# Graph layer: order of the keys' halves, seeds and next-tile halves in the key/value stage

## What was changed

In tiles 2 to 9 of the first half ScalarE takes the keys' halves and the next key seed before the halves of tile t+2, and VectorE takes the keys' low half before normalising and counting, where a tile is prepared. The value units of tiles 0 and 1 are seeded by ScalarE, as later units are, in place of VectorE's addition of the bias, and VectorE's list ahead of the loop is put in another order.

```diff
@@ -671,10 +671,10 @@
             transposes(0, 0)
             node_unit(0, 0, proj[0], S["kv_full"], fresh_x=True, fresh_w=True, next_x=(1, 1))
             node_unit(0, 1, proj[1], S["kv_full"], fresh_x=True)
-            pe.wait_ge(S["kv_low"], 1)
-            node_unit(1, 0, proj[0], S["kv_full"], fresh_w=True)
-            pe.wait_ge(S["kv_low"], 2)
-            node_unit(1, 1, proj[1], S["kv_full"])
+            pe.wait_ge(S["kv_seed"], 1)
+            node_unit(1, 0, proj[0], S["kv_full"], fresh_w=True, seeded=True)
+            pe.wait_ge(S["kv_seed"], 2)
+            node_unit(1, 1, proj[1], S["kv_full"], seeded=True)
 
 
             pe.wait_ge(S["edges_ready"], 1)
@@ -692,7 +692,7 @@
                 s = T * h + t
                 fixed = isinstance(t, int)
                 beside_k, beside_v = kv_halves(h, t, kv_groups(h, t, par))
-                pe.wait_ge(S["kv_seed"], 2 * s - 3)
+                pe.wait_ge(S["kv_seed"], 2 * s - 1)
                 if h == 0:
                     pe.wait_ge(S[f"xT_in{par}"], 32 * t2)
                 node_unit(2 * h, t, proj[0], S["kv_full"], beside_k, fresh_w=(h == 1 and fixed and t == 0), seeded=True)
@@ -702,7 +702,7 @@
                     kv_product(0, T - 1, 1)
                 else:
                     kv_product(h, t - 1, 1 - par)
-                pe.wait_ge(S["kv_seed"], 2 * s - 2)
+                pe.wait_ge(S["kv_seed"], 2 * s)
                 node_unit(2 * h + 1, t, proj[1], S["kv_full"], beside_v, fresh_w=(h == 1 and fixed and t == 0), seeded=True)
 
             kv_tiles(pe, tile)
@@ -1014,11 +1014,21 @@
                     act.wait_ge(SG["gw_lo"], 5)
                 act.activation(g_w[name][:, :, 0, :], g_raw[raw_at], ACT.Copy, scale=W_UP).then_inc(SG["gw_hi"], 1)
 
-            def first_high(s, j):
-
-                act.wait_ge(S["kv_bias"], 2 * j + s + 1)
-                o = (k_half, v_half)[j][s][0]
-                act.activation(o, in_heads(proj[s]), (ACT.Relu, ACT.Copy)[j]).then_inc(S["kv_hi"], 1)
+            def first_high(s):
+
+                act.wait_ge(S["kv_bias"], s + 1)
+                act.activation(k_half[s][0], in_heads(proj[s]), ACT.Relu).then_inc(S["kv_hi"], 1)
+
+            def first_v_high(s):
+
+                act.wait_ge(S["kv_full"], s + 3)
+                act.activation(v_half[s][0], in_heads(proj[s]), ACT.Copy, scale=1.0 / (X_UP * W_UP)).then_inc(S["kv_hi"], 1)
+
+            def first_seed(n, o, bias):
+
+                act.wait_ge(S["kv_low"], n)
+                act.wait_ge(S["bias_in"], 48)
+                act.activation(o[:, :], bias[:, 0:HALF], ACT.Copy, scale=X_UP * W_UP).then_inc(S["kv_seed"], 1)
 
 
             def k_high(s, par):
@@ -1046,17 +1056,16 @@
             weight_high(1, 0)
             xT_high(1)
             weight_high(1, 1)
-            first_high(0, 0)
-            first_high(1, 0)
+            first_high(0)
+            first_seed(1, proj[0], bv_b)
+            first_high(1)
+            first_seed(2, proj[1], bv_b)
             half_high(2, 0, 1)
-            first_high(0, 1)
-            act.wait_ge(S["kv_low"], 3)
-            act.wait_ge(S["bias_in"], 48)
-            act.activation(proj[0][:, :], bk_b[:, 0:HALF], ACT.Copy, scale=X_UP * W_UP).then_inc(S["kv_seed"], 1)
-            first_high(1, 1)
+            first_v_high(0)
+            first_seed(3, proj[0], bk_b)
+            first_v_high(1)
+            first_seed(4, proj[1], bv_b)
             half_high(3, 1, 1)
-            act.wait_ge(S["kv_low"], 4)
-            act.activation(proj[1][:, :], bv_b[:, 0:HALF], ACT.Copy, scale=X_UP * W_UP).then_inc(S["kv_seed"], 1)
 
             def one_hot_src(g, i):
 
@@ -1087,13 +1096,13 @@
                 s = T * h + t
                 last = fixed and s == 2 * T - 1
                 next_half = 1 if fixed and t == T - 1 else h
+                k_high(s, par)
+                if not last:
+                    seed(s + 1, next_half, 0)
                 if h == 0 and not first_counts and not (fixed and t >= T - 2):
                     half_high(t + 2, par, t2 + 1)
-                k_high(s, par)
                 if i:
                     weight_high(i, 0)
-                if not last:
-                    seed(s + 1, next_half, 0)
                 for g in beside_v[:-1]:
                     after_group(*g)
                 if first_counts:
@@ -1362,18 +1371,18 @@
                     dve.wait_ge(SG["w_sum"], 3)
                 dve.tensor_tensor(g_raw[o], g_raw[minuend], g_raw[subtrahend], ALU.subtract).then_inc(SG["w_sum"], 1)
 
-            def first_bias(s, j):
-
-                dve.wait_ge(S["kv_full"], 2 * j + s + 1)
+            def first_bias(s):
+
+                dve.wait_ge(S["kv_full"], s + 1)
                 dve.wait_ge(S["bias_in"], 48)
-                dve.scalar_tensor_tensor(proj[s][:, :], proj[s][:, :], 1.0 / (X_UP * W_UP), (bk_b, bv_b)[j][:, 0:HALF],
+                dve.scalar_tensor_tensor(proj[s][:, :], proj[s][:, :], 1.0 / (X_UP * W_UP), bk_b[:, 0:HALF],
                                          ALU.mult, ALU.add).then_inc(S["kv_bias"], 1)
 
             def first_low(s, j):
 
                 dve.wait_ge(S["kv_hi"], 2 * j + s + 1)
                 high, low = (k_half, v_half)[j][s]
-                scalar, op = ((0.0, ALU.max), (1.0, ALU.mult))[j]
+                scalar, op = ((0.0, ALU.max), (1.0 / (X_UP * W_UP), ALU.mult))[j]
                 dve.scalar_tensor_tensor(low, in_heads(proj[s]), scalar, high, op, ALU.subtract).then_inc(S["kv_low"], 1)
 
 
@@ -1413,13 +1422,13 @@
             weight_low(0, 1)
             xT_low(1)
             weight_low(1, 0)
-            first_bias(0, 0)
-            deviation(2, 0, 1)
+            first_bias(0)
             first_low(0, 0)
             weight_low(1, 1)
-            first_bias(1, 0)
+            first_bias(1)
+            deviation(2, 0, 1)
+            first_low(1, 0)
             normalise(2, 0)
-            first_low(1, 0)
 
             dve.wait_ge(S["edges_in"], 64)
             dst_i, src_i, tile_i = e_dst.bitcast(I32), e_src.bitcast(I32), e_tmp.bitcast(I32)
@@ -1427,6 +1436,7 @@
             step(dve.tensor_reduce(e_min[:, 0:3], dst_i, AX.X, ALU.min))
             step(dve.tensor_reduce(e_span[:, 0:3], dst_i, AX.X, ALU.max))
             half_low(2, 0)
+            first_low(0, 1)
             step(dve.tensor_tensor(e_span[:, 0:3], e_span[:, 0:3], e_min[:, 0:3], ALU.subtract))
             step(dve.tensor_tensor(e_dst, dst_i, lowest, ALU.subtract))
             step(dve.tensor_scalar(tile_i, src_i, 7, None, ALU.logical_shift_right))
@@ -1434,12 +1444,9 @@
             step(dve.tensor_scalar(tile_i, src_i, P - 1, None, ALU.bitwise_and))
             step(dve.tensor_copy(e_src, tile_i))
             dve.nop().then_inc(S["edges_ready"], 1)
-            first_bias(0, 1)
             deviation(3, 1, 1)
-            first_low(0, 1)
-            first_bias(1, 1)
+            first_low(1, 1)
             normalise(3, 1)
-            first_low(1, 1)
             dve.wait_ge(S["counts_diag"], T)
             dve.wait_ge(S["consts"], 3)
             by_node = counts[:, :].rearrange("p (n s) -> p n s", s=T)
@@ -1493,15 +1500,15 @@
                     return
                 if ahead:
                     deviation(t + 2, par, t2 + 1)
-                for g in beside_k[:-1]:
-                    count(*g)
-                if ahead:
+                    k_low(s, par)
                     normalise(t + 2, par)
-                for g in beside_k[-1:]:
-                    count(*g)
-                k_low(s, par)
-                if ahead:
+                    for g in beside_k:
+                        count(*g)
                     half_low(t + 2, par)
+                else:
+                    for g in beside_k:
+                        count(*g)
+                    k_low(s, par)
                 if i:
                     weight_low(i, 0)
                 for g in beside_v:
```

## The computation

```python
xn = _layernorm(x, axis=-1)
x = x + _L0_gnn_ref(xn, edge_index, W, b) + _L0_mix_ref(xn[None], Wq, bq, Wk, bk, Wv, bv, Wo, bo)[0]
x = x + _L0_ffn_ref(_layernorm(x, axis=-1)[None], ...)[0]
# in _L0_mix_ref, per head:
q = relu(split_heads(x @ Wq + bq))
k = relu(split_heads(x @ Wk + bk))
v = split_heads(x @ Wv + bv)
context = einsum('bhld,bhkd->bhlk', q, k) / (l * DH)
attn = einsum('bhlk,bhkd->bhld', context, v)
```

## Where the time went without the edit

| | us |
|---|---|
| three runs, median | 719.57 (719.45 to 720.3) |
| profiled execution | 720.02, span 718.2 |
| busy in the span: TensorE / VectorE / ScalarE / GpSimd | 693.8 / 555.0 / 275.6 / 346.4 |
| a seed, ScalarE L1040, mean | 0.601 |
| a source one-hot on ScalarE, L1063 and L1066, means | 0.392 and 0.401 |
| keys' ReLU L1027 and high half L1030, at 60.67 us | 0.58 and 0.60 |
| counting group's additions L1470, four at 59.59 us; one-hot L1457 | 1.52; 0.65 |
| normalising L1317, at 58.86 us | 0.81 |

### Its profile

One profiled execution on the slowest core, in us unless ns is written; L12 is line 12 of the kernel. 1 busy time (PEld: TensorE's weight loads), 2 busy tenths in 40 slices (PEclk: granted clock), 3 DMA queues, 4 the chain that ended last, 5 costly groups with the idle time before them and its releaser, 6 DMA issues.

```text
span 718.2 us, 11738 instructions
## 1 busy us (share of the span) xinstructions
PE 693.8 (97%) x3800; PEld 350.3 (49%) x3800; DVE 555.0 (77%) x1042; ACT 275.6 (38%) x468; POOL 346.4 (48%) x442
## 2 busy tenths in 40 slices
PE   5998999999999999999999999999999999999996
PEld 3444444444555544566654444444444444446752
DVE  7878777888666788887897765869877779765766
ACT  5144546675554556556323334430000000004641
POOL 3775757988666778874346440011111111113317
PEclk9999999999999999999999999999999999999999
DMA  9825321565000000000000005053422122100707
GB/s 345 258 60 117 79 61 32 174 217 195 0 0 0 1 1 1 1 1 1 1 1 0 1 1 209 26 176 67 111 70 57 57 74 61 35 12 1 118 1 285
DMA packets 52804, 52.28 MB, mean 73 GB/s; under 512 B 36514, under 2 KB 37546, under 8 KB 52752
## 3 DMA queue, kind: packets, MB, share of 16 engines
q1 hardware_dynamic: 52752, 51.61, 24.2%
HBM read 37.96 MB, written 5.12 MB: 60 GB/s over the span
## 4 chain that ended last, share of the span: by engine, by line
PE 74%; DVE 8%; issue 6%; POOL 4%; DMA 3%; SPq 2%; ACT 1%; POOLq 1%; DVEq 1%; ACTq 0%
PE bank L722 14%; PE bank L891 13%; PE bank L767 13%; PE bank L646 13%; PE bank L834 12%; PE bank L939 3%; DVE counts L1470 2%; POOL hot_src L504 2%; DVE mem L1338 2%; PE bank L968 2%; PE bank L628 2%; PE bank L826 1%; DMA mem<-in_x 1%; POOLq L502 1%; DMA mem<-in_L_mix_bo 1%
## 5 line engine op out<-in xcount | busy, mean ns | idle before, releaser
L646 PE MATMUL bank<-mem 128*128 128x512 f16 x960 | 223.1, 380 | 4.8 <-ACT bank L1040 2.5
L504 POOL TENSOR_SCALAR hot_src<-iota_p,src_col 125x128 bf16<-125x128 bf16 x252 | 190.6, 771 | 14.5 <-issue 14.5
L646 PEld LDWEIGHTS bank<-mem 128*128 128x128 f16 (+1 forms) x960 | 89.4, 98 | 102.2 <-issue 5.5
L1470 DVE TENSOR_TENSOR counts<-bank,counts 128x120 f32 x328 | 92.3, 282 | 46.5 <-PE bank L628 8.3
L891 PE MATMUL bank<-mem 128*128 128x512 f16 (+1 forms) x504 | 105.5, 369 | 0.0
L722 PE MATMUL bank<-mem 128*128 128x512 f16 (+2 forms) x576 | 105.1, 339 | 0.0
L767 PE MATMUL bank<-mem 128*128 128x512 f16 x420 | 92.3, 379 | 0.0
L834 PE MATMUL bank<-mem 128*128 128x512 f16 x400 | 88.0, 379 | 0.6 <-DVE mem L1792 0.6
L891 PEld LDWEIGHTS bank<-mem 128*128 128x128 f16 x504 | 49.3, 98 | 53.7 <-issue 0.3
L722 PEld LDWEIGHTS bank<-mem 128*128 128x128 f16 (+1 forms) x576 | 55.3, 98 | 41.2
L587 POOL TENSOR_TENSOR cols<-cols 128x1 f32<-128x1 f32 x10 | 5.5, 555 | 138.9 <-DVE cols L1819 138.9
(11 more groups left out here) (192 smaller groups left out, 872.8 us busy)
## 6 DMA issues: line engine op xcount, KB each, us to landing
mem<-in_x SPq DMA_DIRECT2D x18, 512.0 KB, 3.9
out_x<-mem SPq DMA_DIRECT2D x9, 512.0 KB
mem<-in_L_mix_Wk SPq DMA_DIRECT2D x4, 1024.0 KB, 9.4
mem<-in_L_mix_Wv SPq DMA_DIRECT2D x4, 1024.0 KB, 8.5
mem<-in_L_mix_Wq SPq DMA_DIRECT2D x4, 1024.0 KB, 5.1
mem<-in_L_gnn_W SPq DMA_DIRECT2D x4, 1024.0 KB, 8.0
mem<-in_L_mix_Wo SPq DMA_DIRECT2D x4, 1024.0 KB, 6.2
mem<-in_L_ffn_w_down SPq DMA_DIRECT2D x4, 352.0 KB, 3.0
```

What stands on the lines that cost most here:

```text
L504: pool.tensor_scalar(hot_src[0:EC, i, c, :], iota_p[0:EC, :], src_col[0:EC, i, c:c + 1], None, ALU.is_equal).then_inc(S["hot_src_ready"], 1)
L646: last = pe.matmul(o[:, :], xT[:, a * K + k, bass.ds(t * P, P)], w16[i][:, k, b, :], start=(at == 0 and not seeded), stop=(at == len(parts ...
L1470: dve.tensor_tensor(window, agg[i][:, k * WC:(k + 1) * WC], window, ALU.add).then_inc(S["adj_added"], 1)
```

## Timing with the edit

New time over old: 1.0112, so slower.

The changed kernel takes 727.92 us (727.18 to 728.59, four runs) against 719.6 us of the kernel before in the same comparison: 8.3 us slower, ratio 1.0112 (95% interval 1.01 to 1.0124). The profiled execution took 727.76 us, its span is 725.9 us.

What follows compares the result with a forecast made beforehand. TensorE was taken as the bound in the key/value stage, with short stalls; 1.1 us at the start and about 0.9 us once in tiles 3 to 7, together 2.0 us, gave 717.5 us, range 716.5 to 718.9.

Steps and rivals of the forecast that it cites:

- the change frees the key seed: Tiles 3 to 7: TensorE's five waits for a key seed, 2.5 us in all, look gained.
- The closing step: After the key/value stage: what follows keeps TensorE busy, so the 2.0 us gained together reach the end.
- The way to slower: Count moved behind the keys lengthens the ring 0.6 us in five tiles, start gives its gain back: about 721.6 us; slower 0.05.
- a longer ring in tiles 3 to 7: Keys' and values' low halves, 12.39 us a round before: 0.6 us longer in five tiles, 3.0 us, in the slower case.
- a freed seed gives one gain and not 0.5 us in each tile: Tiles 3 to 7: ring only changes links, 12.3 us a tile as before; TensorE waits for third group's destination one-hot instead.
- The gain forecast there: Tiles 3 to 7: about 0.9 us gained, once.
- The start: First key/value units: 1.30 us wait goes, part of the gain perhaps given back at the second, 1.01 us stall; counted 1.1 us.
- the edge steps: VectorE at the start, started no earlier; with tile 2's transposed loads may give part back where the 1.01 us stall stood.

## Review

### Why the prediction was wrong

**The main cause.** 717.5 us was forecast and 727.92 measured. In ScalarE's list the next key seed (the scaled bias written into the keys' bank for the next tile) was moved not only ahead of the halves of node tile t+2, as the description of the change has it, but by the same two lines also ahead of the weight's high half, in the four tiles that split weights. The seed waits for VectorE's low half of the keys, so VectorE, which needs the weight's high half right behind that, waited 2.50 us in each of the four tiles: 10.0 us against 1.1 before. With these lines alone put back the changed kernel took 719.03 us against 719.8 before; with these lines alone moved in the kernel before it took 728.99 us.

**The step that failed.** The prediction said of the tile order that "the change frees the key seed" and followed it through tiles 3 to 7 only. It named what moves behind the keys there, and did not ask what the seed now stands ahead of in tiles 8 and 9 of the first half and 0 and 1 of the second, where no next tile is prepared and the diff still changes the order. The trace of before has the price: in three of these tiles VectorE comes from the keys' low half to the weight's without a wait, in the fourth it waits 1.1 us; with seed (0.60 us) and weight high half (1.90 us) between the two it must wait 2.5 us in all four.

**The closing step failed with it.** "Since what follows keeps TensorE busy, it reaches the end" took a busy TensorE for a stage that only TensorE limits. In the weight tiles VectorE had hardly any slack: busy for 10.82 us of the 12 us from 135 to 147 us, with TensorE waiting for its counts. With the seed moved in one of these tiles only, a wait of 2.50 us on VectorE put TensorE back by 2.45 us at full clock, and the kernel was slower by 2.2 us in that execution and by 3.2 us in the median (ratio 1.0044, 1.0027 to 1.0061).

**The way to slower was priced for another mechanism.** It was 721.6 us, for a longer ring in tiles 3 to 7: there the values' low half on VectorE, seed and key halves on ScalarE, and the keys' low half on VectorE wait for each other in turn, once round in a tile. That ring did not grow. The keys' low half comes 3.22 us behind the values' (3.4 had been worked out) and the next values' 8.99 us behind that (8.9), 12.21 us a round, where 12.3 had been worked out and rounds of 12.2 to 12.4 stood before. VectorE's timeline of the changed kernel:

```profile
94.48 0.69 DVE L1393 TENSOR_TENSOR mem<-bank,mem 128x512 f16<-128x512 f32 x1 [0.85 <-ACT mem L1040]
...
103.48 0.68 DVE L1399 SCALAR_TENSOR_TENSOR mem<-bank,mem 128x512 f16<-128x512 f32 x1
...
106.70 0.69 DVE L1393 TENSOR_TENSOR mem<-bank,mem 128x512 f16<-128x512 f32 x1 [0.85 <-ACT mem L1040]
...
115.69 0.68 DVE L1399 SCALAR_TENSOR_TENSOR mem<-bank,mem 128x512 f16<-128x512 f32 x1
```

**Tiles 3 to 7 held.** The argument that a freed seed gives one gain and not 0.5 us in each tile was right: the seed waits of 2.5 us in five tiles are gone, and four new waits for the destination one-hot, 2.0 us, stand in their place. One of them in TensorE's timeline of the changed kernel, on the third group of the tile, as had been said:

```profile
98.30 0.38 PE L628 MATMUL bank<-hot_dst,hot_src 125*128 125x120 bf16 x4 [0.48 <-DVE hot_dst L1464]
```

The gain forecast there was 0.9 us, once. Between the third counting group of tile 3 and the first of tile 4 TensorE's lead over the kernel before grew from 0.28 to 1.23 us, 0.95 us in one step, and at the first groups of tiles 5 to 8 it was 1.07 to 1.34 us. With the weight half put back the same step is 0.95 us again; with the start alone there is none (0.90 and 0.89 us). How much of it reaches the end is not measured closely: the kernel took 719.03 us with the weight half put back and 719.52 us with the start alone.

**The start was sized too high.** 1.1 us was counted from two waits, 1.30 us for the first key unit's low half and 1.01 us for the seed ahead of tile 2; the start alone made no difference that can be measured (ratio 1.0001, 0.9991 to 1.0011). Both waits went: TensorE ran through the four first units without a gap. But it then waited 1.23 us for the edge steps on VectorE, and 0.98 in place of 0.70 us at the product in tile 3. TensorE's timeline of the changed kernel:

```profile
16.33 17.43 PE L646 MATMUL bank<-mem 128*128 128x512 f16 x80
35.00 0.37 PE L684 MATMUL bank<-ident,mem 128*125 128x128 f32 x1 [1.23 <-DVEq L1446]
...
36.69 5.35 PE L646 MATMUL bank<-mem 128*128 128x512 f16 x24
```

The prediction had named the edge steps as what might give part back; the part was larger. And the 1.30 us were those of one execution: with the start left as it was, two other kernels show the same wait at 1.12 and 0.50 us. VectorE goes on from the load of node tile 2 at 21.56 to 21.78 us in all three; the wait is shorter where TensorE's first units began later (16.43 us against 15.84). Tile 2 began at 37.03 to 37.25 us in these three traces and at 36.08 to 37.16 us in the three with the new start, 0.5 us earlier on average. The edge steps began at 28.5 us as before, but were over at 34.9 and not at 33.4 us: the low half of the first value unit (0.68 us) now stands among them, and one of them took 0.9 us longer (last section).

**The clock was not the cause.** In the changed kernel the granted clock fell behind the two longest stalls of TensorE, 2.96 and 3.16 us. Stretches of its profile (us; TensorE busy, granted clock, DMA share, GB/s):

```profile
140.00:143.00 3.00, 1.73 (x9) 0.81 0.84 287
143.00:146.00 3.00, 3.00 (x14) 0.62 0.19 68
...
167.00:170.00 3.00, 0.15 (x2) 0.86 1.00 366
170.00:173.00 3.00, 3.00 (x12) 0.57 0.03 12
```

It is the lower of the clock's two levels, 1.2 and not 2.4 GHz, with stretches that mix both: twelve matmuls that take 2.76 us took 4.44 and 3.91 us there. But the fall came behind the stalls. With the seed moved in one tile the profiled execution lost 2.0 us of span (720.2 against 718.2) at a clock of 1.00 throughout that stretch. With the seed moved in all four in the kernel before, the clock fell behind the first long stall only and stayed at 1.00 behind the second, of 3.00 us, and that execution still took 728.38 us. In the changed kernel the first slow stretch cost nothing that shows, as TensorE came early to a later count all the same:

```profile
155.52 0.37 PE L628 MATMUL bank<-hot_dst,hot_src 125*128 125x120 bf16 x4 [0.95 <-DVE counts L1477]
```

Behind the second TensorE's lag went from 7.27 to 7.66 us, so the slow matmuls hold about 0.4 of the 8.3 us in this trace (an estimate from these starts).

### What to carry to other kernels

An instruction that is moved ahead in an engine's list takes its wait with it: read the new list from that place down, in every kind of tile that runs the same code, and ask of each instruction that now stands behind it who needs it next. Here that was 0.60 us of work with a wait for VectorE, put ahead of 1.90 us that VectorE itself needed. Where two engines already follow each other in a ring, freeing one link moves the wait to the next and gains once, not in every tile. A wait that ends with a load is not a constant of the kernel: the same one was 0.50, 1.12 and 1.30 us here, so it is sized from more than one trace.

### What the runs showed of the hardware

An operation on VectorE took 1.26 us in place of 0.36 when it fell beside a clearing of memory on GpSimd. It is one of the edge steps, 128 x 375 int32 with a constant. VectorE in the changed kernel:

```profile
31.68 0.55 DVE L1441 TENSOR_TENSOR mem<-mem,cols 128x375 f32<-128x375 int32 x1
32.26 1.26 DVE L1442 TENSOR_SCALAR mem<-mem 128x375 int32<-128x375 int32 x1
33.55 0.55 DVE L1443 SCALAR_TENSOR_TENSOR mem<-mem 128x375 f32<-128x375 f32 x1
34.14 0.36 DVE L1444 TENSOR_SCALAR mem<-mem 128x375 int32<-128x375 int32 x1
```

GpSimd in the changed kernel:

```profile
31.51 1.80 POOL L496 MEMSET mem<- 128x2048 f16 x1
```

The memset ends at 33.31 us and the operation at 33.52. Before, the memset ran from 29.75 to 31.56 us, and the same operation came after it and took 0.36 us; in the kernel with the weight half put back and in that with the start alone it took 1.26 us again, beside the memset each time, and ended 0.21 us after it in all three. The change brought the two together, since GpSimd's list was held back by the deviation of tile 2, now later. No run took the memset away, so the link is read from times that agree, not tested. The Trainium skill, SBUF — State Buffer, section Who interferes with whom, says of the port pair that VectorE and GpSimd share that a `tensor_scalar` in a mode with two ports must wait for the whole of a GpSimd instruction that holds the pair, and that an operation with two inputs does not wait for one that only writes. The trace agrees: the `tensor_scalar` lasts until the memset is over, and the operation ahead of it, with two inputs and beside the same memset, took 0.55 us and was over 1.1 us before the memset ended. In which mode the `tensor_scalar` ran, no row shows.

The granted clock, seen above, fell behind stalls of TensorE of 2.94, 2.96 and 3.16 us and not behind stalls of 2.58 and 3.00 us, so a stall's length alone does not tell in these runs whether it falls.
